# A token-by-token prologue with 14 dummy products ahead of value tile 0, and all token tiles normalised on VectorE

## The chip, the cores and the metric

One Trainium2 chip, eight cores. Each core runs the same program on its own tokens; nothing is exchanged. TensorE (PE) multiplies, ScalarE (ACT) and VectorE (DVE) read PSUM and convert, GpSimd (POOL) works on SBUF only, SyncE (SP) issues the transfers. Each engine runs its instructions in order and waits on semaphores. The metric is the device time in microseconds of the slowest core.

## What is computed

One transformer layer with a gated feed-forward branch. All inputs are as in the reference, cut here to its core:

```python
xn = _layernorm(x)                                    # x: (4, 1024, 512)
qkv = xn @ Wqkv + bqkv                                # 16 heads of 32
scores = einsum('bhid,bhjd->bhij', q, k) / sqrt(32) + alibi_causal_bias
s = (softmax(scores) @ v) @ Wo + bo
gate, up = split(xn @ dequant_fp4(gate_up_packed, gate_up_scales).T)   # 2 x 1408
y = (silu(gate) * up) @ dequant_fp4(down_packed, down_scales).T
g = silu(y / sqrt(mean(y * y) + 1e-6))
out = x + s * g
```

## The kernel before

A core has the 1024 tokens of one batch entry as keys, and four of their eight tiles of 128 tokens as queries and for the feed-forward part. Every operand of TensorE is split in two 16-bit floats: ScalarE writes the high half (line 837 for weights, 844 for token tiles and probabilities, 895 for values), VectorE the low half by a subtraction (lines 997, 1006, 1078), in part GpSimd (524, 532). A product is then three matmuls per 128 rows of the contraction (high x high, high x low, low x high), so 12 matmuls with 512 columns for one tile ("products", line 655).

The program has a prologue and then 64 steps of attention, between whose parts the feed-forward products are laid. The order of the prologue on TensorE is a list, `PROLOGUE` (line 153): ("x", t) turns normalised token tile t by four transposes (line 647) into a PSUM bank, ("v", t) computes the values of tile t (12 products, tile 0 apart at line 693 with the high halves first), ("qk", i) one of three parts of q and k of the first four heads, ("dec", d) four products that turn and scale 4-bit weights (line 676). ScalarE's order follows that list; the order of VectorE and GpSimd is written out by hand. After the list come `scores(0)`, `scores(1)` (line 740) and the first gate product, which waits for the low halves of decodes 0 to 3, all written by GpSimd (line 532).

Ahead of a token tile's transposes stand: the load (SyncE, line 441), the statistics (VectorE, 980 to 986), the power -1/2 (GpSimd, 513), and the normalisation, a subtraction and a multiplication: VectorE (991) for tiles 0 to 4 and 6, GpSimd (518) for tiles 5 and 7. Tiles 2 to 7 are loaded in pairs. Two PSUM banks take turns for the tiles turned, so a tile waits for the low half of the tile two before it; two banks (`work`) take turns for the products.

Before the list TensorE runs 11 matmuls on zeros (line 788), whose results nobody reads. GpSimd's queue after the token tiles: the bias (600), four scale blocks (551), q/k parts 0 and 1 (524), decode 0 (532), q/k part 2, decode 1, a scale block, decode 2, a scale block, decode 3. SyncE issues eight transfers for q and k of the first head as soon as their halves are there (489, 496), and `scores(0)` waits for all eight.

## Time and profile before

| | us |
|---|---|
| three runs | 260.82, 261.91, 300.58 (median 261.91) |
| the profiled execution | 260.92 |
| its longest span, first to last instruction (cores 2 and 3) | 259.1 |
| its shortest span (core 1) | 257.5 |
| TensorE busy on core 3 | 244.0 (94%) |
| VectorE, ScalarE, GpSimd busy on core 3 | 196.2, 175.1, 123.5 |

Times in the rows are counted from the span's start of their core. A row of a timeline is a run of like instructions: start, length, engine, line, operation, output and inputs, count, and in brackets how long the engine had been idle before it and what ended that. "issue" in the brackets is time for which the profile shows no releaser. A duration of matmuls has the time in it that the last one's result needs to come out, so groups overlap by some 0.16 us; two starts give the true distance. PEclk is the granted clock as a share of 2.4 GHz.

### The profile page before, as it was taken

What the parts mean: (1) busy time and instruction counts of PE and PEld (TensorE: products, weight loads), DVE (VectorE), ACT (ScalarE), POOL (GpSimd) and SP (SyncE); (2) the same over time, 40 slices, a digit from 0 to 9 for tenths busy, and PEclk for the clock granted to TensorE, in tenths of its full rate; (3) what the DMA queues carried; (4) which work ended last, traced back from release to release, by engine and by line L of the source; (5) the groups of instructions that cost most, each with busy time, mean ns of one, the idle gap of its engine ahead of it and who ended that gap; (6) DMA issues with size and microseconds to landing.
All of it is one profiled execution on the core that took longest, in us unless ns stands there. A gap on an engine that the chain in (4) does not pass through costs nothing.

```text
span 259.1 us, 5454 instructions; the slowest of 8 cores (257.5 to 259.1 us)
## 1 busy us (share of the span) xinstructions
PE 244.0 (94%) x1931; PEld 144.9 (56%) x1931; DVE 196.2 (76%) x430; ACT 175.1 (68%) x314; POOL 123.5 (48%) x141
## 2 busy tenths in 40 slices
PE   8498989999897999999999999999999999999993
PEld 3143544466564666656666666565666656666541
DVE  4558896677799998777878779897879668777244
ACT  3414457568978798866887887968686668678220
POOL 2013978806757366723145864656141140305782
PEclk9779999999999999999999999999999999999999
DMA  7899101220202020232011020202042110400004
GB/s 189 246 292 298 38 0 51 71 58 6 61 3 62 3 61 4 68 102 52 19 45 42 21 60 5 63 6 58 10 136 100 44 51 13 162 3 1 3 1 162
DMA packets 14763, 17.28 MB, mean 67 GB/s; under 512 B 3088, under 2 KB 9360, under 8 KB 14608
## 3 DMA queue, kind: packets, MB, share of 16 engines
q1 hardware_dynamic: 14736, 16.93, 22.7%
q8 instruction: 16, 0.26, 0.4%
q14 instruction: 11, 0.09, 0.1%
HBM read 9.58 MB, written 1.05 MB: 41 GB/s over the span
## 4 chain that ended last, share of the span: by engine, by line
PE 82%; ACT 5%; issue 4%; DVE 3%; DMA 3%; POOL 1%; SPq 1%; ACTq 0%; DVEq 0%; POOLq 0%
PE work L655 47%; PE pt L647 14%; PE ops L760 7%; PE longs L740 4%; PE pt L676 3%; DMA h_region<-in_wqkv 3%; PE work L693 2%; PE longs L774 2%; PE shorts L740 2%; ACT pt_sb L844 1%; PE work L774 1%; PE shorts L774 1%; POOL wgu_sb L532 1%; ACT wqkv_sb L837 1%; DVE pt_sb L1008 1%
## 5 line engine op out<-in xcount | busy, mean ns | idle before, releaser
L1008 DVE SCALAR_TENSOR_TENSOR pt_sb<-pt,pt_sb 128x512 f16<-128x512 f32 (+1 forms) x96 | 54.9, 598 | 26.9 <-ACT pt_sb L844 26.6
L655 PE MATMUL work<-xT,wgu_sb 128*128 128x512 f16 x264 | 64.5, 379 | 0.3 <-POOL wgu_sb L532 0.3
L844 ACT ACTIVATE pt_sb<-pt 128x512 f16<-128x512 f32 (+1 forms) x96 | 46.5, 517 | 13.5 <-PE pt L647 13.4
L868 ACT ACTIVATE scores_sb<-scores_sb,mn 128x256 f32<-128x256 f32 (+1 forms) x64 | 52.8, 825 | 2.5 <-DVE mn L1062 2.4
L647 PE MATMUL pt<-ident,scores_sb 128*128 128x128 f32 x320 | 46.1, 274 | 0.7 <-ACT x_region L881 0.4
L647 PEld LDWEIGHTS pt<-ident,scores_sb 128*128 128x128 f32 x320 | 37.3, 141 | 12.5 <-issue 3.3
L551 POOL TENSOR_TENSOR x_region<-ident,scales_in 128x512 f16<-128x512 f16 (+2 forms) x36 | 34.5, 969 | 20.4 <-DVE code_bits L1039 14.2
L655 PEld LDWEIGHTS work<-xT,wgu_sb 128*128 128x128 f16 x264 | 23.6, 98 | 21.7 <-issue 0.8
L655 PE MATMUL work<-xT,wqkv_sb 128*128 128x512 f16 x144 | 35.1, 379 | 0.6 <-issue 0.6
L1062 DVE CUSTOM_DVE_ANT_0 scores_sb<-longs,dist 128x1024 f32<-128x1024 f32 (+1 forms) x32 | 34.6, 1082 | 0.0
L655 PE MATMUL work<-wqkv_sb,h_region 128*128 128x512 f16 x132 | 31.4, 379 | 0.0
L760 PEld LDWEIGHTS ops<-vals,pt_sb 128*128 128x128 f16 x640 | 28.0, 97 | 4.5
L760 PE MATMUL ops<-vals,pt_sb 128*128 128x66 f16 x640 | 29.8, 193 | 0.0
L574 POOL TENSOR_TENSOR h_region<-th,h_region 128x512 f16<-128x512 f32 x11 | 12.7, 1158 | 34.5 <-ACT h_region L916 34.5
L655 PE MATMUL work<-wqkv_sb,xT 128*128 128x512 f16 x84 | 19.3, 380 | 1.1 <-DVE xT L1006 1.1
L655 PEld LDWEIGHTS work<-xT,wqkv_sb 128*128 128x128 f16 x144 | 13.1, 98 | 12.9 <-issue 0.8
L524 POOL TENSOR_TENSOR qk_nat<-tf,qk_nat 128x512 f16<-128x512 f32 x12 | 14.8, 1235 | 10.4 <-ACT qk_nat L863 10.4
L655 PEld LDWEIGHTS work<-wqkv_sb,h_region 128*128 128x128 f16 x132 | 12.0, 98 | 11.6
L1062 DVE CUSTOM_DVE_ANT_0 scores_sb<-shorts,dist 128x256 f32<-128x256 f32 (+1 forms) x32 | 17.6, 548 | 0.1
L740 PE MATMUL longs<-k,q 128*128 128x512 f16 x64 | 17.3, 353 | 0.0
L532 POOL TENSOR_TENSOR wgu_sb<-x_region,wgu_sb 128x512 f16<-128x512 f32 (+1 forms) x14 | 15.4, 1099 | 3.6 <-ACT wgu_sb L884 3.6
L562 POOL TENSOR_TENSOR xo<-ored,rsum 128x128 f32<-128x128 f32 x16 | 6.7, 420 | 20.0 <-DVE ored L1071 19.9
(86 smaller groups left out, 335.7 us busy)
## 6 DMA issues: line engine op xcount, KB each, us to landing
k<-qk_nat SPq DMA_DIRECT2D x64, 64.0 KB, 2.0
h_region<-in_wqkv SPq DMA_DIRECT2D x12, 256.0 KB, 7.1
q<-qk_nat SPq DMA_DIRECT2D x64, 32.0 KB, 1.9
x_region<-in_x SPq DMA_DIRECT2D x3, 512.0 KB, 9.5
x_region<-in_wo SPq DMA_DIRECT2D x1, 1024.0 KB, 5.5
x_region<-in_x SPq DMA_DIRECT2D x1, 1024.0 KB, 5.0
out<-x_region SPq DMA_DIRECT2D x4, 256.0 KB, 2.2
code_region<-in_gu_packed SPq DMA_DIRECT2D x1, 704.0 KB, 9.1
```

The costliest lines, as they stand in the source:

```text
L524: nc.gpsimd.tensor_tensor(qk_nat[:, buf, 1, cols], tf[:, i % 2, :], qk_nat[:, buf, 0, cols], ALU.subtract).then_inc(qk_lo, 1)
L532: nc.gpsimd.tensor_tensor(lo, staged[:, n % 2, 0:dec_width(d)], hi, ALU.subtract).then_inc(dec_lo, 1)
L551: nc.gpsimd.tensor_tensor(diag[k % 2][:, q * n * P:(q + 1) * n * P].rearrange("p (b e) -> p b e", b=n), ident16[:, :].unsqueeze(1).broadca ...
L574: nc.gpsimd.tensor_tensor(hT[i][:, 1, :], th[:, i % 2, :], hT[i][:, 0, :], ALU.subtract).then_inc(h_lo, 1)
L647: mm = nc.tensor.transpose(pt[u % 2][:, i * P:(i + 1) * P], source(i), ident[:, :])
L655: mm = nc.tensor.matmul(dst, *terms[i], start=(i == 0), stop=(i == n - 1))
L740: mm = nc.tensor.matmul(slots[s % 2][:, c:e], q4[:, h % 2, i * P:(i + 1) * P], k4[:, h % 2, c:e], start=True, stop=True)
L760: mm = nc.tensor.matmul(dst, pt_sb[:, place, c, b * P:(b + 1) * P], vals[:, t, h, :], start=(t == 0 and c == 0), stop=(t == 2 * i + 1 and ...
L844: nc.scalar.activation(dst, src, ACT.Copy, scale=scale).then_inc(unit_hi, 1)
L868: nc.scalar.activation(scores_of[n], scores_of[n], ACT.Exp, bias=mn[:, s % 4:s % 4 + 1], scale=-1.0).then_inc(exp_done, 1)
L1008: nc.vector.scalar_tensor_tensor(out=dst, in0=src, scalar=scale, in1=hi, op0=ALU.mult, op1=ALU.subtract).then_inc(unit_lo, 1)
L1062: nc.vector.tensor_tensor_reduce(scores_of[n], slots[s % 2][:, 0:WIDTH[n]], dist[:, S - WIDTH[n]:S], -SLOPES[s // QT] / QK_SCALE ** 2, 3e3 ...
```

## The change

One function is edited, in five places.

1. `X_LOADS`: tiles 0 to 5 are loaded one by one, 6 and 7 as a pair. The loads stand at the same place in SyncE's queue, around the first q/k weights. VectorE's statistics and GpSimd's power come one tile at a time with them.
2. `PROLOGUE`: value tile 4 moves ahead of token tiles 6 and 7, value tile 5 ahead of q/k part 1, so decodes 1 and 2 come in a row.
3. TensorE: 14 more matmuls on zeros (`BRIDGE`) behind token tile 1 and ahead of value tile 0.
4. GpSimd normalises nothing; VectorE does tiles 5 and 7 too.
5. ScalarE's and VectorE's orders: the halves of token tiles 0 and 1 come behind value weight block 0 (of four) alone; token tile 2's high half ahead of value tile 1's; the low halves and normalisations are taken tile by tile. `ident16` is cast behind `colb`.

```diff
@@ -103,6 +103,7 @@
 WO_AT = 53
 TAIL_WEIGHTS = [1.0, 1.0]
 WARM_UP = 11
+BRIDGE = 14
 
 
 def gated_attention_ffn(nc, x, wqkv, colb_t, bv, wo, bo, gu_packed, gu_scales, dn_packed, dn_scales,
@@ -119,7 +120,7 @@
     DN_T = D // P
     STEPS = HEADS * QT
 
-    X_LOADS = [(0,), (1,)] + [(t, t + 1) for t in range(2, NT, 2)]
+    X_LOADS = [(t,) for t in range(6)] + [(6, 7)]
     load_of = [j for j, tiles in enumerate(X_LOADS) for _ in tiles]
 
 
@@ -151,7 +152,7 @@
 
 
     PROLOGUE = [("x", 0), ("x", 1), ("v", 0), ("v", 1), ("x", 2), ("x", 3), ("v", 2), ("v", 3), ("x", 4), ("x", 5),
-                ("qk", 0), ("x", 6), ("x", 7), ("v", 4), ("qk", 1), ("dec", 0), ("qk", 2), ("dec", 1), ("v", 5),
+                ("qk", 0), ("v", 4), ("x", 6), ("x", 7), ("v", 5), ("qk", 1), ("dec", 0), ("qk", 2), ("dec", 1),
                 ("dec", 2), ("v", 6), ("dec", 3), ("v", 7)]
     assert first_dec[1] == 4
     PLAN = fill_plan(STEPS, FT, QT)
@@ -452,10 +453,10 @@
             load_x(1)
             sp.dma_start(ident[:, :], ident_t).then_inc(ident_in, 16)
             load_w("v")
-            load_x(2)
-            load_x(3)
+            for j in range(2, 6):
+                load_x(j)
             load_w(0)
-            load_x(4)
+            load_x(6)
             sp.dma_start(col[:, :], col_t).then_inc(small_in, 16)
             sp.dma_start(colb[:, :], colb_t).then_inc(small_in, 16)
             sp.dma_start(gu_in, gu_packed.bitcast(U32)).then_inc(gu_loaded, 16)
@@ -513,11 +514,6 @@
                 nc.gpsimd.tensor_tensor(rstd[:, a:e], base[:, a:e], neghalf[:, 0:e - a],
                                         ALU.pow).then_inc(rstd_done, 1)
 
-            def normalise(t):
-                pool.wait_ge(rstd_done, load_of[t] + 1)
-                nc.gpsimd.tensor_scalar(x_buf[:, t, :], x_buf[:, t, :], mv[:, t, 0:1], rstd[:, t:t + 1],
-                                        ALU.subtract, ALU.mult).then_inc(xn_done[t], 1)
-
             def qk_to_lo(i):
                 buf, cols, _, _ = qk_place(i)
                 pool.wait_ge(qk_hi, i + 1)
@@ -594,8 +590,6 @@
             pool.wait_ge(const_done, 1)
             for j, tiles in enumerate(X_LOADS):
                 token_scales(j)
-                if j >= 3:
-                    normalise(tiles[1])
             pool.wait_ge(bias_in, 16)
             nc.gpsimd.tensor_scalar(bv_sb[:, :], bv_sb[:, :], V_SCALE, None, ALU.mult).then_inc(bias_done, 1)
             for q in range(4):
@@ -788,6 +782,9 @@
                 nc.tensor.matmul(longs[:, 0:512], pt_sb[:, 0, 0, 0:P], pt_sb[:, 0, 0, :], start=True, stop=True)
             pe.wait_ge(ident_in, 16)
             for kind, i in PROLOGUE:
+                if (kind, i) == ("v", 0):
+                    for _ in range(BRIDGE):
+                        nc.tensor.matmul(longs[:, 0:512], pt_sb[:, 0, 0, 0:P], pt_sb[:, 0, 0, :], start=True, stop=True)
                 if kind == "x":
                     pe.wait_ge(xn_done[i], 1)
                     fill_transposes(unit[kind, i], lambda k: x_buf[:, i, k * P:(k + 1) * P], KT)
@@ -930,22 +927,31 @@
 
             act.wait_ge(const_done, 1)
             nc.scalar.activation(mn[:, 0:1], neghalf[:, 0:1], ACT.Exp).then_inc(table_loaded, 1)
-            for k in range(KT - 1):
-                w_to_hi("v", k)
-            for kind, i in PROLOGUE:
+            def prologue_hi(kind, i):
                 if kind == "x":
                     unit_to_hi(unit[kind, i], xT[:, 0, :, i * P:(i + 1) * P], KT * P, KT)
                 elif kind == "dec":
                     dec_to_hi(i)
                 else:
                     first_read(kind, i)
-                if (kind, i) == ("x", 0):
-                    w_to_hi("v", KT - 1)
-                if (kind, i) == ("x", 3):
-                    w_to_hi(0, 0)
-                    w_to_hi(0, 1)
-                elif (kind, i) in (("v", 5), ("v", 6)):
-                    w_to_hi(1, i - 5)
+
+            w_to_hi("v", 0)
+            prologue_hi("x", 0)
+            prologue_hi("x", 1)
+            for k in range(1, KT):
+                w_to_hi("v", k)
+            prologue_hi("v", 0)
+            prologue_hi("x", 2)
+            prologue_hi("v", 1)
+            prologue_hi("x", 3)
+            prologue_hi("v", 2)
+            w_to_hi(0, 0)
+            w_to_hi(0, 1)
+            prologue_hi("v", 3)
+            for item in PROLOGUE[8:]:
+                prologue_hi(*item)
+                if item in (("v", 5), ("v", 6)):
+                    w_to_hi(1, item[1] - 5)
             for s in range(LAST + 1):
                 if s < STEPS:
                     exponent(s)
@@ -1130,39 +1136,43 @@
             normalise(0)
             normalise(1)
             w_to_lo("v", 0)
+            prologue_lo("x", 0)
+            prologue_lo("x", 1)
             w_to_lo("v", 1)
-            prologue_lo("x", 0)
             w_to_lo("v", 2)
             w_to_lo("v", 3)
-            prologue_lo("x", 1)
             token_stats(2)
-            prologue_lo("v", 0)
+            token_stats(3)
             normalise(2)
             normalise(3)
+            prologue_lo("v", 0)
+            token_stats(4)
             prologue_lo("x", 2)
+            token_stats(5)
             prologue_lo("x", 3)
-            token_stats(3)
             prologue_lo("v", 1)
             normalise(4)
-            token_stats(4)
+            normalise(5)
             prologue_lo("v", 2)
             w_to_lo(0, 0)
             w_to_lo(0, 1)
+            token_stats(6)
+            prologue_lo("x", 4)
             prologue_lo("v", 3)
-            prologue_lo("x", 4)
+            normalise(6)
+            normalise(7)
             prologue_lo("x", 5)
-            normalise(6)
-            nc.vector.tensor_copy(ident16[:, :], ident[:, :]).then_inc(ident16_done, 1)
             dve.wait_ge(small_in, 32)
             nc.vector.tensor_tensor(colb[:, :], colb[:, :], col[:, 8:16], ALU.mult).then_inc(colb_done, 1)
+            nc.vector.tensor_copy(ident16[:, :], ident[:, :]).then_inc(ident16_done, 1)
             decode(0, 0)
+            prologue_lo("v", 4)
             prologue_lo("x", 6)
             prologue_lo("x", 7)
             decode(0, 1)
-            prologue_lo("v", 4)
+            prologue_lo("v", 5)
             decode(1, 0)
             decode(1, 1)
-            prologue_lo("v", 5)
             w_to_lo(1, 0)
             prologue_lo("v", 6)
             w_to_lo(1, 1)
```

TensorE from its first instruction on, before. Line 788 are the dummy matmuls, 647 the transposes of tiles 0 and 1, 693 value tile 0, 655 value tile 1.

```order
L788 MATMUL longs<-pt_sb 128x512 x11
L647 MATMUL pt<-ident,x_region 128x128 x8
L693 MATMUL work<-wqkv_sb,xT 128x512 x12
L655 MATMUL work<-wqkv_sb,xT 128x512 x12
L647 MATMUL pt<-ident,x_region 128x128 x8
```

The same place with the change, where the lines are 782, 641, 787 (the new dummies), 687 and 649.

```order
L782 MATMUL longs<-pt_sb 128x512 x11
L641 MATMUL pt<-ident,x_region 128x128 x8
L787 MATMUL longs<-pt_sb 128x512 x14
L687 MATMUL work<-wqkv_sb,xT 128x512 x12
L649 MATMUL work<-wqkv_sb,xT 128x512 x12
```

The 14 dummies stand between the transposes and value tile 0; nothing else has moved there.

ScalarE's first work, before: 837 is a weight block's high half, 844 a token tile's, 895 a value tile's.

```order
L837 ACTIVATE wqkv_sb<-h_region 128x512 x3
L844 ACTIVATE xT<-pt 128x4x128
L837 ACTIVATE wqkv_sb<-h_region 128x512
L844 ACTIVATE xT<-pt 128x4x128
L895 ACTIVATE vals<-work 128x16x32 x2
```

With the change (834, 841, 892):

```order
L834 ACTIVATE wqkv_sb<-h_region 128x512
L841 ACTIVATE xT<-pt 128x4x128 x2
L834 ACTIVATE wqkv_sb<-h_region 128x512 x3
L892 ACTIVATE vals<-work 128x16x32
L841 ACTIVATE xT<-pt 128x4x128
```

Both token tiles stand ahead of weight blocks 1 to 3 and behind block 0.

TensorE at the end of the prologue, before, from the third part of q and k on: 655 is a value tile where `wqkv_sb` stands first behind the arrow, a q/k part where `xT` does; 676 is a decode.

```order
L655 MATMUL work<-xT,wqkv_sb 128x512 x12
L676 MATMUL pt<-x_region,code_bits 128x128 x4
L655 MATMUL work<-wqkv_sb,xT 128x512 x12
L676 MATMUL pt<-x_region,code_bits 128x128 x4
L655 MATMUL work<-wqkv_sb,xT 128x512 x12
L676 MATMUL pt<-x_region,code_bits 128x128 x4
L655 MATMUL work<-wqkv_sb,xT 128x512 x12
L740 MATMUL shorts<-k,q 128x256
```

With the change:

```order
L649 MATMUL work<-xT,wqkv_sb 128x512 x12
L670 MATMUL pt<-x_region,code_bits 128x128 x8
L649 MATMUL work<-wqkv_sb,xT 128x512 x12
L670 MATMUL pt<-x_region,code_bits 128x128 x4
L649 MATMUL work<-wqkv_sb,xT 128x512 x12
L734 MATMUL shorts<-k,q 128x256
```

One value tile has left this stretch for an earlier place, and decodes 1 and 2 stand together; behind the last q/k part TensorE has two value tiles and three decodes to do, not three and three.

## Rows read from the trace of the kernel before

**Rows 1.** Spans and mean granted clock of the cores.

```profile
core 3: 259.1 us, clock 0.986
core 4: 258.9 us, clock 0.991
```

**Rows 2.** TensorE's timeline of core 3, 0 to 56 us.

```profile
6.95 0.66 PE L647 MATMUL pt<-ident,x_region 128*128 128x128 f32 x4 [0.22 <-DVE x_region L991]
11.14 5.30 PE L693 MATMUL work<-wqkv_sb,xT 128*128 128x512 f16 x12 [3.54 <-ACT xT L844]
16.24 2.84 PE L655 MATMUL work<-wqkv_sb,xT 128*128 128x512 f16 x12
...
21.07 5.48 PE L655 MATMUL work<-wqkv_sb,xT 128*128 128x512 f16 x24 [1.12 <-DVE xT L1006]
...
28.00 2.75 PE L655 MATMUL work<-xT,wqkv_sb 128*128 128x512 f16 x12 [0.58 <-issue]
...
31.46 2.75 PE L655 MATMUL work<-wqkv_sb,xT 128*128 128x512 f16 x12
34.05 2.75 PE L655 MATMUL work<-xT,wqkv_sb 128*128 128x512 f16 x12
37.51 0.38 PE L676 MATMUL pt<-x_region,code_bits 128*128 128x128 f16 x4 [0.70 <-issue]
...
48.76 0.27 PE L740 MATMUL shorts<-k,q 128*128 128x256 f16 x1
...
49.77 1.89 PE L655 MATMUL work<-xT,wgu_sb 128*128 128x512 f16 x8 [0.31 <-POOL wgu_sb L532]
```

**Rows 3.** TensorE's timeline of core 4.

```profile
7.66 0.65 PE L647 MATMUL pt<-ident,x_region 128*128 128x128 f32 x4 [0.27 <-DVE x_region L991]
11.84 4.42 PE L693 MATMUL work<-wqkv_sb,xT 128*128 128x512 f16 x12 [3.53 <-ACT xT L844]
16.10 2.75 PE L655 MATMUL work<-wqkv_sb,xT 128*128 128x512 f16 x12
...
48.53 0.27 PE L740 MATMUL shorts<-k,q 128*128 128x256 f16 x1
```

**Rows 4.** ScalarE's timeline of core 3.

```profile
5.44 0.63 ACT L837 ACTIVATE wqkv_sb<-h_region 128x512 f16<-128x512 f32 x1 [3.22 <-DMA h_region<-in_wqkv]
...
11.29 0.63 ACT L837 ACTIVATE wqkv_sb<-h_region 128x512 f16<-128x512 f32 x1 [0.21 <-DMA h_region<-in_wqkv]
...
20.56 1.16 ACT L837 ACTIVATE wqkv_sb<-h_region 128x512 f16<-128x512 f32 x2
...
40.52 0.78 ACT L856 ACTIVATE tf<-work,colb,col 128x512 f32<-128x512 f32 x1 [1.10 <-PE work L655]
41.33 0.62 ACT L863 CAST qk_nat<-tf 128x512 f16<-128x512 f32 x1
```

**Rows 5.** GpSimd's timeline of core 3.

```profile
42.02 1.16 POOL L524 TENSOR_TENSOR qk_nat<-tf,qk_nat 128x512 f16<-128x512 f32 x1 [1.00 <-ACT qk_nat L863]
...
44.28 1.04 POOL L551 TENSOR_TENSOR x_region<-ident,scales_in 128x512 f16<-128x512 f16 x1
```

**Rows 6.** VectorE's timeline of core 3: a normalisation, two steps of decoding.

```profile
5.37 0.54 DVE L991 TENSOR_SCALAR x_region<-x_region,mv,rstd 128x512 f32<-128x512 f32 x1
...
34.04 0.28 DVE L1036 TENSOR_SCALAR code_bits<-code_region 128x256 uint32<-128x256 uint32 x1
...
37.59 1.26 DVE L1039 SCALAR_TENSOR_TENSOR code_bits<-raised,code_bits 128x256 uint32<-128x256 uint32 x1
```

**Rows 7.** SyncE's timeline of core 3.

```profile
42.45 2.43 SPq L496 DMA_DIRECT2D k<-qk_nat  x4
```

**Rows 8.** The page's part 6: output, count, KB each, median us to landing.

```profile
k<-qk_nat SPq DMA_DIRECT2D x64, 64.0 KB, 2.0
```

**Rows 9.** ScalarE's timeline of core 4.

```profile
9.39 1.91 ACT L837 ACTIVATE wqkv_sb<-h_region 128x512 f16<-128x512 f32 x3 [7.17 <-DMA h_region<-in_wqkv]
```

**Rows 10.** Core 6, one microsecond: the five engines' busy time, granted clock, DMA.

```profile
8.00:9.00 1.00, 0.72 (x4) 0.32 (x2) 0.34 (x1) 0.12 (x1) 0.00 (x0) 0.52 0.81 160
```

## The prediction, made before the changed kernel ran

> **What bounds the kernel now.** I read the spans of the cores first, then TensorE's timeline over the first 56 us, then the timelines of the engines that it waits for. TensorE is nearly always busy from 50 us on, and the time ahead of that differs from core to core. On core 3 the first score product starts at 48.76 us of a span of 259.1 [rows 1, 2]: 210.34 us remain. On core 4 it is 48.53 of 258.9, 210.37 us [rows 1, 3]. So whatever the prologue gives or takes goes into the span one to one, and the slowest core counts. The profiled run took 260.92 us, 1.82 more than its longest span.
>
> In the prologue of core 3 [rows 2] TensorE is through with token tile 1 at 6.95 + 0.66 = 7.61 us and stands idle for 3.54 us. Value tile 0 (line 693) then takes from 11.14 to 16.24, 5.10 us for 12 products. The same 12 at full clock take 34.05 - 31.46 = 2.59 us, 0.216 us each. The profile grants 0.50 in such a stretch, that is 1.2 GHz for 2.4. Further waits stand at 21.07 (1.12 us, VectorE's low halves of token tile 3), at 28.00 (0.58, the first q/k weights' low halves, which VectorE ends just before it), at 37.51 (0.70, GpSimd's scales) and at 49.77 (0.31, the low half of the last decoded weights on GpSimd). "issue" as the releaser at two of them hides that.
>
> **The change part by part, on core 3.**
> *ScalarE's order.* The halves of token tiles 0 and 1 now come behind weight block 0 alone, not behind blocks 0 to 2. In the trace of before ScalarE waits for block 0 until 5.44 and for block 3 until 11.29 [rows 4]; the tiles' transposes are there at 6.7 and 7.6, so their high halves are done by 8.3, in idle time. Cost nothing here. They are now queued behind block 0's load, though, and ahead of blocks 1 to 3, which matters on a core where block 0 is late (below).
> *The 14 dummy products.* They follow tile 1's transposes: 7.4 + 14 x 0.216 = 10.4 us at full clock. At the low clock they would take 14 x 5.10/12 = 5.95 us, to 13.4; that is the other bound. I take the first, since the transposes before them already run near the full rate. They lie in the idle stretch, and value tile 0 needs weight block 3 anyway, which ScalarE has ready at 11.29 + 0.63 = 11.92. Then 9 products remain (the fourth, and eight with a low half): 9 x 0.216 = 1.94 us. Value tile 1 starts at 13.9 where it was 16.24: **2.3 us gained**, if the clock holds.
> *The order behind it.* From value tile 1 to the first score TensorE took 48.76 - 16.24 = 32.52 us, of which the three waits above are 2.40; one more, ahead of value tile 3, is hidden in the 24 products of 5.48 us, where two groups need 2.75 + 2.59: 0.14. So 29.98 us are work, and the work is the same. The wait behind token tile 3 stays at 1.2, since it is one transpose, ScalarE's half and VectorE's half in a row, whatever lies ahead. Value tile 3's wait goes, and that for the q/k weights goes too: VectorE has their low halves at about 23.8, TensorE comes at about 24.9. The scales' wait shrinks but stays: GpSimd waits for tile 7's transposes, lays four scales (1.04 us each [rows 5]), and VectorE's last codes fall now beside such a scale. Beside GpSimd an operation on the codes takes 1.26 us where it takes 0.28 alone [rows 6]; half a microsecond of such company costs 0.36. With it the wait is 0.3 us. So TensorE is at the first score after 30.0 + 1.2 + 0.3 = 31.5 us, at **45.4 us** where it was 48.76, 3.4 us earlier.
> The Trainium skill (SBUF — State Buffer, "SBUF: two separate sides") has VectorE and GpSimd take a shared pair of ports as an exclusive lock, the loser blocked for the whole instruction. The trace agrees in kind (0.28 against 1.26); by the lock the codes would wait for the scale beside them to end, 0.5 us and not 0.36, and the sum would be 0.14 later.
> *What gates the first gate product.* It needs four decoded tiles' low halves from GpSimd. The last q/k product ends at 13.9 + 8 x 2.6 + 6 x 0.44 + 0.22 + 1.5 of waits + 0.2 of switches = 39.3 us; ScalarE then needs 0.80 and 0.62 [rows 4]; it is 40.8. GpSimd then has one q/k half, three decoded halves and two scales to do in a row (the order now puts decodes 1 and 2 together and so binds GpSimd, not TensorE): 4 x 1.15 + 2 x 1.0 [rows 5] = 6.6 us. **Gate product at 47.5 us**, where it was 49.77. So of the 3.4 us gained 1.1 are given back: a new wait of 1.5 us stands ahead of the gate, and core 3 nets 2.3. What TensorE needed there before was 0.31.
> *q and k.* The first score needs eight transfers; the last four issues took 2.43 us [rows 7] and one lands after 2.0 us [rows 8]. GpSimd frees the second half at 38.7; eight issues bring the last one to 43.0, landed at 45.1: level with TensorE, cost 0 to 0.5 us, and the gate wait covers it.
> *VectorE's eight normalisations.* Two more at 0.54 us each [rows 6], in stretches where it waits for ScalarE; GpSimd is rid of its two. I count nothing for both: tiles 6 and 7 are ready at 27.2 and wanted at 30. *Single loads* move the same bytes in the same place; tile 2 lands sooner by half a pair, and nobody waits for it.
>
> **The slowest core.** On core 4 block 0 arrives late: ScalarE starts on it at 9.39 [rows 9]. In the new order it does block 0, two token halves and blocks 1 to 3 from there, 5 x 0.53 + 0.63 (0.53 apart by the pair of 1.16 [rows 4]) = 3.3 us, to 12.7. Value tile 1 starts at 12.7 + 1.94 = 14.6 where it was 16.10 [rows 3], a gain of 1.5. The rest nets nothing, as on core 3: 258.9 - 1.5 = 257.4 us. Cores 2 and 3, the slowest now, come to about 256.8. So the longest span is **257.4**, 1.7 less than 259.1; bounds are 2.3 (if the late core gains as core 3) and 1.0. With the 1.82 outside: 260.92 - 1.7 = 259.2 us. The median of the runs shown is 261.91, 1.0 above the profiled one. I put the forecast 0.3 above the sum for this: **259.5 us**.
>
> **Rivals.**
> *A, the forecast: clock holds, gate bound by GpSimd.* 259.5, own range 258.3 to 260.5. Chance 0.55.
> *B, the clock falls at the new wait.* Ahead of the gate TensorE is idle for some 1.5 us in a stretch of 2.1. On core 6 of the trace the granted clock is down to 0.52 between 8 and 9 us although TensorE is busy for 0.72 of it [rows 10], so a full idle gap of 3.5 us isn't needed. Against it: the waits of 1.12 us at 21.07 never did it. Price: core 4's value tile 0 lay in one low stretch and took 16.10 - 11.84 = 4.26 for 2.59 [rows 3], 1.67 us. If it hits the slowest core, 259.5 + 1.7 = 261.2; if another, about 260.5. Chance 0.25. The Trainium skill (TensorE: Matmul & The Clock Gate, "Part 1: The HAM clock gate") says that idle time drops the array to half rate and that only sustained work restores it. That is B's mechanism, and by it alone the sum would be B's 261.2.
> *C, the transfers decide.* Block 3 lands as late as before or a little later on some core, and block 0 too; then the saved order saves 1 us or less: 260.4 to 261. Chance 0.12.
> *D, slower.* The dummies meet a low clock on the slowest core: 5.95 us from 8.3 (core 4's tile 1 is done then [rows 3]) hold value tile 0 until 14.3, and if the clock is still low there its 12 products take 5.1 more: value tile 1 at 19.4 for 16.1, +3.3 us, 264. It decides from the point at which the dummies end behind 13.5. The transposes at 0.66 us for four speak against it. Chance 0.05, and 0.03 that the changes in order do nothing.
>
> **How the numbers follow.** The range takes in A with its bounds, B and most of C: 258.2 to 261.5. Under 2% (5.2 us) a change can hardly be told from none by these measurements. A gain over 2% needs the prologue to lose 5 us, more than the idle 3.5 plus the clock's 2.5 can give with the new wait: 0.02. A loss over 2% needs D and more: 0.02. Within: 0.96.
>
> **What would show it.** Right: granted clock 1.00 from 5 to 45 us on all cores, line 687 in under 3.7 us, value tile 1 at 13.5 to 14.7, the first score near 45.4, a wait of over 1 us ahead of the first gate product ended by GpSimd's line 528, and about 210 us from there on. Wrong: a clock row of 0.50 behind 45 us (B), value tile 1 later than 15 us on some core (C, D), or a wait at token tile 6 or value tile 4 ended by VectorE, which would mean that its eight normalisations cost something after all.

## The result, and the profile after

The changed kernel takes 261.13 us where the kernel before takes 261.89 (medians of 20 runs each). The ratio is 0.9975, 95% interval 0.9968 to 0.9982: 0.7 us faster, a quarter of a per cent, where 2.4 us were forecast. The profiled execution took 260.59 us, the one before 260.92. In some executions one or more pairs of cores are held at a lower clock (0.81 for some 159 us in the two profiled ones, e3 and e6) and take about 277 us or more; these are not counted below, and they are 20 of 81 executions of the kernel before and e5, 11 of 66 of the kernels with the dummies and the new order, and 24 of 28 of those with the dummies and the old order (e3, e6, e7, e11).

The spans of the cores after [rows 1]:

```profile
core: us from the first to the last instruction, mean granted TensorE clock
core 0: 258.3 us, clock 0.993
...
core 3: 258.8 us, clock 0.991
core 4: 256.5 us, clock 1.000
...
core 7: 258.6 us, clock 1.000
```

The low clock of the prologue is gone, yet four cores (0, 3, 5 and 6) have a clock under 1 again; three of them, at 258.7 to 258.8 us, are the longest. Cores 1 and 2 took 257.5 and 258.0 with whole clock. TensorE's timeline of core 3 after, to be held against [rows 2]:

```profile
7.64 3.18 PE L787 MATMUL longs<-pt_sb 128*128 128x512 f16 x14
10.67 0.81 PE L687 MATMUL work<-wqkv_sb,xT 128*128 128x512 f16 x3
11.74 2.12 PE L687 MATMUL work<-wqkv_sb,xT 128*128 128x512 f16 x9 [0.26 <-ACT wqkv_sb L834]
13.69 2.75 PE L649 MATMUL work<-wqkv_sb,xT 128*128 128x512 f16 x12
...
18.39 5.34 PE L649 MATMUL work<-wqkv_sb,xT 128*128 128x512 f16 x24 [1.07 <-DVE xT L1012]
...
36.16 0.38 PE L670 MATMUL pt<-x_region,code_bits 128*128 128x128 f16 x4 [0.33 <-issue]
...
45.03 0.28 PE L734 MATMUL shorts<-k,q 128*128 128x256 f16 x1
...
48.00 2.51 PE L649 MATMUL work<-xT,wgu_sb 128*128 128x512 f16 x8 [2.26 <-POOL wgu_sb L528]
```

The dummies run at full clock (3.18 us for 14), value tile 1 starts at 13.69 for 16.24, the first score at 45.03 for 48.76. Then TensorE stands for 2.26 us where it stood for 0.31. What the clock does there, for a core on which it falls and one on which it doesn't (busy time of the engines, PEclk, DMA):

```profile
core 0: us, PE busy (x) PEld busy (x) DVE busy (x) ACT busy (x) POOL busy (x), PEclk, DMA share, GB/s
47.00:51.00 4.00, 3.33 (x9) 1.21 (x10) 0.50 (x2) 1.15 (x1) 2.51 (x3) 0.57 0.29 70
...
core 4: us, PE busy (x) PEld busy (x) DVE busy (x) ACT busy (x) POOL busy (x), PEclk, DMA share, GB/s
47.00:51.00 4.00, 3.54 (x18) 1.81 (x19) 1.43 (x6) 2.00 (x3) 2.31 (x3) 1.00 0.25 62
```

In the same 4 us core 0 gets through 9 matmuls at a mean clock of 0.57, core 4 through 18 at 1.00: behind the wait core 0 is at the lower level of 1.2 GHz. The Trainium skill's rule cited in the prediction (TensorE: Matmul & The Clock Gate, "Part 1: The HAM clock gate"), that idle time drops the array to half rate, is what happened on core 0, and not on core 4.

From the gate product on a core needs 209.09 to 209.20 us with whole clock and 210.67 to 210.80 where it fell, 1.6 us more on the mean. So each span is a sum of three stretches, and the table gives them as means over the cores of each profiled execution; the ratio is to the kernel before, from all its executions that are counted. "Fallen" counts the cores that need over 210.6 us behind the gate.

| kernel | value tile 1 starts | to gate product | from there | fallen | mean span | longest | ratio, 95% |
|---|---|---|---|---|---|---|---|
| before | 15.64 | 33.46 | 209.33 | 0 of 8 | 258.4 | 259.1 | 1 |
| after | 13.90 | 34.30 | 209.94 | 4 of 8 | 258.1 | 258.8 | 0.9975 [0.9968, 0.9982] |
| e1, 10 fillers at the gate | 14.18 | 34.97 | 209.14 | 0 of 8 | 258.3 | 259.5 | 0.9971 [0.9956, 0.9986] |
| e9, 6 fillers | 13.87 | 34.35 | 209.17 | 0 of 8 | 257.4 | 259.1 | 0.9951 [0.9932, 0.9970] |
| e12, one more scale | 13.97 | 35.34 | 210.52 | 6 of 8 | 259.8 | 262.2 | 1.0071 [1.0043, 1.0099] |
| e2, scales last | 14.17 | 32.77 | 209.17 | 0 of 8 | 256.1 | 256.6 | 0.9900 [0.9878, 0.9923] |
| e10, the same again | 13.99 | 32.76 | 209.30 | 0 of 8 | 256.0 | 257.8 | 0.9916 [0.9884, 0.9948] |
| e5, before, scales last | 16.23 | 33.56 | 209.29 | 0 of 8 | 259.1 | 259.8 | 1.0003 [0.9976, 1.0031] |
| e4, no dummies | 16.00 | 34.45 | 210.17 | 5 of 8 | 260.6 | 262.4 | 1.0097 [1.0069, 1.0125] |
| e7, before and dummies | 14.14 | 33.70 | 209.31 | 0 of 8 | 257.1 | 258.2 | 0.9922 [0.9884, 0.9960] |
| e11, old order | 14.09 | 33.83 | 209.28 | 0 of 8 | 257.2 | 258.3 | none |
| e8, GpSimd normalises | 14.14 | 34.31 | 209.62 | 2 of 8 | 258.1 | 259.1 | none |

Before to after: 1.74 us gained ahead of value tile 1, 0.84 lost up to the gate, 0.61 lost behind it. 0.29 are left of 1.74 in the mean span.

### The profile page after: what moved, and what is told of

Read it like the earlier page. It is cut to its first block, busy times and chain, and to the rows that moved or that the text cites. A ratio compares the mean times of both kernels' runs of the same rounds, so it can differ in the third digit from the quotient of the medians.

```text
span 258.8 us, 5488 instructions; the slowest of 8 cores (256.5 to 258.8 us)
## 1 busy us (share of the span) xinstructions
PE 245.3 (95%) x1945; PEld 146.2 (56%) x1945; DVE 197.0 (76%) x434; ACT 175.3 (68%) x314; POOL 119.6 (46%) x141
## 4 chain that ended last, share of the span: by engine, by line
PE 82%; ACT 4%; issue 3%; DVE 3%; DMA 3%; POOL 2%; SPq 1%; POOLq 0%; ACTq 0%; DVEq 0%
PE work L649 47%; PE pt L641 15%; PE ops L754 7%; PE longs L734 4%; DMA h_region<-in_wqkv 3%; PE pt L670 3%; PE longs L768 2%; PE shorts L734 2%; POOL wgu_sb L528 1%; ACT pt_sb L841 1%; PE work L768 1%; PE shorts L768 1%; ACT tf L853 1%; PE work L687 1%; POOL x_region L547 1%
## 5 line engine op out<-in xcount | busy, mean ns | idle before, releaser
L649 PE MATMUL work<-xT,wgu_sb 128*128 128x512 f16 x264 | 65.5, 383 | 2.3 <-POOL wgu_sb L528 2.3
## 6 DMA issues: line engine op xcount, KB each, us to landing
h_region<-in_wqkv SPq DMA_DIRECT2D x12, 256.0 KB, 7.4
x_region<-in_x SPq DMA_DIRECT2D x6, 256.0 KB, 7.9
out<-x_region SPq DMA_DIRECT2D x4, 256.0 KB, 2.1
```

Of the source, the lines that this page charges most:

```text
L649: mm = nc.tensor.matmul(dst, *terms[i], start=(i == 0), stop=(i == n - 1))
```

## The experiments

**What the wait at the gate costs.** GpSimd's timeline of core 3 after, as in [rows 5], and VectorE's beside it:

```profile
40.68 1.38 POOL L520 TENSOR_TENSOR qk_nat<-tf,qk_nat 128x512 f16<-128x512 f32 x1 [0.98 <-ACT qk_nat L860]
42.02 1.15 POOL L528 TENSOR_TENSOR wgu_sb<-x_region,wgu_sb 128x512 f16<-128x512 f32 x1
43.13 1.03 POOL L547 TENSOR_TENSOR x_region<-ident,scales_in 128x512 f16<-128x512 f16 x1
44.13 1.61 POOL L528 TENSOR_TENSOR wgu_sb<-x_region,wgu_sb 128x512 f16<-128x512 f32 x1
45.70 1.04 POOL L547 TENSOR_TENSOR x_region<-ident,scales_in 128x512 f16<-128x512 f16 x1
46.70 1.16 POOL L528 TENSOR_TENSOR wgu_sb<-x_region,wgu_sb 128x512 f16<-128x512 f32 x1
```

```profile
40.36 0.68 DVE L1003 SCALAR_TENSOR_TENSOR wqkv_sb<-h_region,wqkv_sb 128x512 f16<-128x512 f32 x1
44.04 0.68 DVE L1003 SCALAR_TENSOR_TENSOR wqkv_sb<-h_region,wqkv_sb 128x512 f16<-128x512 f32 x1
```

Six operations run without a gap from 40.68 to 47.86, and the gate product starts 0.14 later. e1_fill and e9_fill6 leave this row as it is and keep TensorE at work beside it:

```diff
             scores(1)
+            pe.wait_ge(*bank_free(("gate", 0)))
+            for _ in range(FILL):            # 10 in e1_fill, 6 in e9_fill6
+                nc.tensor.matmul(bank_of(("gate", 0))[:, :], pt_sb[:, 0, 0, 0:P], pt_sb[:, 0, 0, :], start=True, stop=True)
```

> The changed kernel with 10 more dummy products between the second score product and the first gate product, in the bank that the gate product will write. No work is moved. Theory T (the gain is lost because TensorE's wait of 2.2 us ahead of the first gate product lets the clock fall on about half of the cores, and the slowest of eight is always one of them): granted clock 0.996 or more on every core, the gate product at 48.0 us as before, because GpSimd still ends last; the span of the slowest core about 257.6 to 258.2 where the changed kernel has 258.8 to 259.6; time 259.6 to 260.0, ratio to the kernel before 0.991 to 0.993. Rival C (late weight transfers on the slowest core decide): the clock is whole too, but the time stays at 261.1 or near it, ratio 0.997. Rival V (the eight normalisations on VectorE cost it): no change, 261.1.

> The changed kernel with 6 dummy products between the second score and the first gate product, where the first experiment had 10 and overshot: there they ended at 48.79 us on core 0, while GpSimd's fourth decoded half was there at 48.1. Six take 1.3 us of the wait of 2.2 and cannot delay the gate product. Theory: they do nothing but keep TensorE working, so the clock stays whole on all cores, the stretch from value tile 1 to the gate stays 34.3 us, the gate comes at 47.5 to 49.4, and the slowest span is 257.4 to 258.6 as on the changed kernel's cores whose clock held: median 259.3 to 260.0, ratio 0.990 to 0.993. Rival: a remaining wait of 0.9 us still drops the clock on some cores (209.1 us behind the gate on some, 210.7 on others): 261.1. Second rival: the clock isn't what costs; 210.7 us behind the gate on some cores with a clock that is whole.

TensorE on core 0 of e1_fill:

```profile
46.08 0.28 PE L735 MATMUL shorts<-k,q 128*128 128x256 f16 x1 [0.85 <-DMA k<-qk_nat]
...
46.63 2.32 PE L800 MATMUL work<-pt_sb 128*128 128x512 f16 x10
48.79 1.89 PE L650 MATMUL work<-xT,wgu_sb 128*128 128x512 f16 x8
```

and on core 3 of e9_fill6:

```profile
45.41 0.28 PE L735 MATMUL shorts<-k,q 128*128 128x256 f16 x1 [0.53 <-DMA k<-qk_nat]
...
45.96 1.46 PE L800 MATMUL work<-pt_sb 128*128 128x512 f16 x6
47.89 1.89 PE L650 MATMUL work<-xT,wgu_sb 128*128 128x512 f16 x8 [0.47 <-POOL wgu_sb L529]
```

With ten, no core of the profiled execution falls, but the gate product now follows the fillers: 34.97 us from value tile 1 for 34.30, and the kernel is no faster than the changed one (0.991 to 0.993 was expected). With six, GpSimd ends the wait again on core 3 (0.47 us left), the mean stretch is 34.35, all eight cores need 209.08 to 209.28 behind the gate, and the ratio is 0.9951 [0.9932, 0.9970] for 0.9975: the fallen clock costs 1.6 us on a core that it hits and, as far as two intervals that just touch can say, some 0.24% of the kernel. Over all counted executions, a core has a mean clock of 0.993 or less 74 times out of 152 in the changed kernel, 3 times out of 88 in e1 and 4 times out of 72 in e9. The gain of e9 is less than was expected (0.990 to 0.993), as another core becomes the slowest. Core 4 of e9_fill6 is the longest, 259.1 us:

```profile
6.90 0.63 PE L642 MATMUL pt<-ident,x_region 128*128 128x128 f32 x4 [1.48 <-DVE x_region L1001]
...
8.54 4.62 PE L788 MATMUL longs<-pt_sb 128*128 128x512 f16 x14
13.00 2.75 PE L688 MATMUL work<-wqkv_sb,xT 128*128 128x512 f16 x12
```

Its token tile 0 was late, TensorE stood for 1.48 us, and the 14 dummies took 4.62 us instead of 3.18: they met a low clock and held value tile 0 until 13.00, where core 3 after has it at 10.67. That is rival D on one core, at a price of 2 us, since the clock was whole again for value tile 0. The same befell one core each in the profiled executions of e3, e8 and e10.

In both runs the scores also waited for a transfer of k (0.85 and 0.53 us), which the changed kernel doesn't do, and in e1_fill this is why the fillers ran over. On each of its eight cores the gate product starts 2.71 us behind the first score; with the score at the changed kernel's 31.37 us from value tile 1 that makes 34.08, ahead of GpSimd's 34.30. SyncE's k issues on core 0, of the changed kernel and of e1_fill:

```profile
40.84 2.49 SPq L497 DMA_DIRECT2D k<-qk_nat  x4
```

```profile
41.40 3.25 SPq L498 DMA_DIRECT2D k<-qk_nat  x4
```

These four issues take 2.43 to 2.50 us on the eight cores of the changed kernel and 2.92 to 3.75 us in e1_fill and e9_fill6. Between 38 and 47 us every core of these two also shows one transfer of the instruction queue, which no core of the changed kernel has there. That the one delays the other is likely but not shown.

*The other way round*, e12_one_more_scale lengthens the wait by one scale on GpSimd:

```diff
-            dec_to_lo(3)
             lay_scales(1, 2)
+            dec_to_lo(3)
```

> The changed kernel with one more scale tile (the third of block 1) ahead of the fourth decoded tile on GpSimd: the suspected wait, longer by one scale of 1.03 us. Theory: the stretch from value tile 1 to the gate is 34.30 + 1.03 = 35.3 us on all cores, the wait ahead of the gate 3.2 us, and the clock falls there on all eight cores, where it fell on half of them: behind the gate 210.7 us or more on each. Slowest span 258.8 + 1.0 = 259.8 to 260.4, median 262.0 to 262.8, ratio 1.000 to 1.004. Rival: GpSimd's row isn't what the gate waits for (a transfer or ScalarE is): the stretch stays at 34.3, median 261.1. Second rival: the clock falls by chance and not by the length of the wait: 209.1 us behind the gate still on half of the cores.

The gate products of its cores 0 and 7 (two timelines of TensorE; first the one that fell):

```profile
49.58 2.47 PE L649 MATMUL work<-xT,wgu_sb 128*128 128x512 f16 x8 [3.19 <-POOL wgu_sb L528]
```

```profile
49.16 1.89 PE L649 MATMUL work<-xT,wgu_sb 128*128 128x512 f16 x8 [3.25 <-POOL wgu_sb L528]
```

The stretch is 35.34 us, 1.04 more, as GpSimd's row says. Six cores fall (all eight were expected), core 1 for longer than the others: it needs 212.0 us behind the gate. The ratio, 1.0071, is worse than expected (1.000 to 1.004) for that core. So the wait is GpSimd's, and a longer one did not make the fall certain. That it makes it more frequent, 6 of 8 cores for 11 of 24 at 2.2 us, is likely but too few cores to show.

**Where the wait comes from.** e2_scales_last, and e10 again in more rounds, take the two scales out of GpSimd's row:

```diff
-            lay_scales(1, 0)
             dec_to_lo(2)
-            lay_scales(1, 1)
             dec_to_lo(3)
-            lay_scales(1, 2)
-            lay_scales(1, 3)
+            for q in range(4):
+                lay_scales(1, q)
```

> The changed kernel with GpSimd's four scale blocks of the second batch laid behind the low half of decode 3, where two of them stood between decodes 1, 2 and 3. Theory T: GpSimd's row of work ahead of the gate loses 2.0 us, the gate product comes at 46.4 us (then bound by ScalarE's halves of decode 3, at 45.1) for 48.0, the wait there is 0.6 to 0.8 us, no core's clock falls; slowest span 255.8 to 256.6, time 257.7 to 258.4, ratio 0.984 to 0.987. If only the wait counts and not the clock: 259.5, ratio 0.991. Rival C or V: 261.1, ratio 0.997. If the second batch's scales come too late for its first decode (57 us before), a new wait there gives part of it back.

> The changed kernel with all four scale tiles of block 1 behind the fourth decoded tile on GpSimd, as in the second experiment (259.55 us, ratio 0.990), in more rounds: the best version found. Theory: the same stretch of 32.75 us from value tile 1 to the gate, clock whole, spans 255.4 to 256.9, median 258.4 to 259.6, ratio 0.987 to 0.991. Rival: the first result was a lucky chip, with value tile 1 late on no core; then some core has it at 15.1 or later, a span of 257.1, and the median is 259.5 to 260.

GpSimd on core 3 of e2_scales_last, and then TensorE:

```profile
42.84 2.26 POOL L528 TENSOR_TENSOR wgu_sb<-x_region,wgu_sb 128x512 f16<-128x512 f32 x2
45.94 1.15 POOL L528 TENSOR_TENSOR wgu_sb<-x_region,wgu_sb 128x512 f16<-128x512 f32 x1 [0.84 <-ACT wgu_sb L879]
```

```profile
47.24 1.89 PE L647 MATMUL work<-xT,wgu_sb 128*128 128x512 f16 x8 [0.69 <-DVE vals L1082]
```

GpSimd now waits for ScalarE (0.84 us) in front of the last decoded half: its own row isn't the bound any more. (TensorE's row names a value half of VectorE, which ends at about the same time; GpSimd's half ends at 47.09, and the gate product follows 0.15 later, as it does in the changed kernel.) The mean stretch is 32.77 us, 1.53 less; the wait is 0.69 and no core falls. At 0.9900 and 0.9916 it is the fastest version tried, 0.8 to 1.0% under the kernel before. Both are worse than was expected (0.984 to 0.987, then 0.987 to 0.991): the rival of e10 took place, with value tile 1 of its core 4 at 15.81 and a span of 257.8, where the dummies met the low clock. The same edit on the kernel before is e5_before_scales_last:

> The kernel before with one edit: GpSimd lays the four scale tiles of block 1 behind the fourth decoded tile, not between the decoded tiles. It is the control of the second experiment: in the changed kernel that edit took 1.55 us off the stretch from value tile 1 to the first gate product and, by keeping the clock, 1.6 us more on the cores whose clock had fallen. Theory: in the kernel before TensorE stands only 0.31 us ahead of the gate, on all cores, since GpSimd's row is hidden behind q/k work; the edit takes away 0.3 us at most, the clock does not fall there, and the sum is 260.9 - 0.3 = 260.6 for a profiled run, 261.6 as median (ratio 0.997 to 1.000). Rival: the two scales hold the kernel before as much as the changed one, somewhere in front of the first score (VectorE beside GpSimd), and the edit alone brings over 1 us: 260.5 or less as median. Shown by: the stretch from value tile 1 to the gate product, 33.46 us on core 3 before.

It changes nothing (33.56 for 33.46, ratio 1.0003), as the theory had it: there each scale lies in time that GpSimd spends waiting for ScalarE. In the kernel before, on core 3, the third and the fourth decoded half:

```profile
45.66 1.23 POOL L532 TENSOR_TENSOR wgu_sb<-x_region,wgu_sb 128x512 f16<-128x512 f32 x1 [0.33 <-ACT wgu_sb L884]
...
48.47 1.15 POOL L532 TENSOR_TENSOR wgu_sb<-x_region,wgu_sb 128x512 f16<-128x512 f32 x1 [0.59 <-ACT wgu_sb L884]
```

The new order of TensorE is what has put the scales on the path, and e6_old_order and e11_old_order_again show it from the other side. Each is the changed kernel with the old list, and VectorE's order with it:

```diff
-                ("qk", 0), ("v", 4), ("x", 6), ("x", 7), ("v", 5), ("qk", 1), ("dec", 0), ("qk", 2), ("dec", 1),
+                ("qk", 0), ("x", 6), ("x", 7), ("v", 4), ("qk", 1), ("dec", 0), ("qk", 2), ("dec", 1), ("v", 5),
```

> The changed kernel with the old order of the later prologue: value tile 4 behind token tile 7 and value tile 5 behind the second decoded tile, on TensorE, ScalarE and VectorE; all else (dummies, loads, the early order, eight normalisations on VectorE) stays changed. Theory: the 0.8 us that the stretch from value tile 1 to the gate grew (33.5 us before, 34.3 after, on every core) come from the new order, which puts decoded tiles 1, 2 and 3 close together ahead of the gate, so that GpSimd's row ends late. With the old order the stretch is 33.5 again, the gate product comes 0.8 earlier, the wait ahead of it is about 1 us or less and the clock falls on fewer cores: median 259.5 to 260.5, ratio 0.990 to 0.995. Rival 1: GpSimd's row hangs on the end of the q/k products, which both orders share; then the stretch stays at 34.3, the wait at 2.2 and the clock falls as before: 261.1. Rival 2: the old order brings back a wait of its own ahead of the scales or of value tile 4 of 0.5 to 1 us, which feeds into the first score and shortens the wait at the gate by as much: gate as in the changed kernel or 0.3 earlier, whole clock, 260 us.

> The changed kernel with the old order of value tiles 4 and 5 and the decoded tiles, as in the sixth experiment, where six undisturbed cores had spans of 256.7 to 257.5 us with whole clock, 33.8 us from value tile 1 to the gate and 1.02 from the first score to it. Theory: without disturbed cores its slowest span is 257.0 to 258.0 us, median 258.9 to 259.8, ratio 0.989 to 0.992; level with the kernel before plus the dummies alone (0.992). So the new order is worth less than nothing: it turns short waits in front of the scores, which the clock survives, into one of 2.2 us, which it doesn't. Rival: the old order's shorter wait is chance, the clock falls on some core of most runs, and it comes to 260.5 to 261.

TensorE on core 5 of e11, then GpSimd:

```profile
28.68 0.63 PE L641 MATMUL pt<-ident,x_region 128*128 128x128 f32 x4 [0.93 <-DVE xT L1012]
...
35.34 0.38 PE L670 MATMUL pt<-x_region,code_bits 128*128 128x128 f16 x4 [0.85 <-issue]
...
46.59 0.27 PE L734 MATMUL shorts<-k,q 128*128 128x256 f16 x1
...
47.61 1.89 PE L649 MATMUL work<-xT,wgu_sb 128*128 128x512 f16 x8 [0.32 <-POOL wgu_sb L528]
```

```profile
43.49 1.23 POOL L528 TENSOR_TENSOR wgu_sb<-x_region,wgu_sb 128x512 f16<-128x512 f32 x1 [0.33 <-ACT wgu_sb L881]
...
46.30 1.16 POOL L528 TENSOR_TENSOR wgu_sb<-x_region,wgu_sb 128x512 f16<-128x512 f32 x1 [0.59 <-ACT wgu_sb L881]
```

Two waits stand ahead of the first score (0.93 ahead of token tile 7, which neither the kernel before nor the changed one has, and 0.85 for the scales); it is 1.44 us later counted from value tile 1 (32.81 for 31.37). The gate product is nonetheless 0.47 earlier (33.83 for 34.30), since GpSimd waits for ScalarE twice and its scales cost nothing. The wait at the gate is 0.32, and none of the 14 cores of the two profiled executions that are not at 0.81 falls. Their spans are 256.5 to 258.3; two executions of e11, 260.12 and 259.27 us, are counted and none of e6, so there is no ratio. This is in the main the second rival of e6. The order accounts for 0.47 of the 0.84 us that were lost up to the gate. The other 0.37 (33.83 for the 33.46 of the kernel before) stay with the old order and lie ahead of the score (32.81 for 32.44).

**What each part is worth.** e3_before_bridge and e7_before_bridge_again put only the dummies into the kernel before, e4_no_bridge takes only them out of the changed one (`BRIDGE = 0`):

```diff
             for kind, i in PROLOGUE:
+                if (kind, i) == ("v", 0):
+                    for _ in range(BRIDGE):
+                        nc.tensor.matmul(longs[:, 0:512], pt_sb[:, 0, 0, 0:P], pt_sb[:, 0, 0, :], start=True, stop=True)
```

> The kernel before with the 14 dummy products ahead of value tile 0 and nothing else: the old order, loads in pairs, two normalisations on GpSimd. Theory T: the clock holds, value tile 0 takes 2.6 to 3.4 us for 5.1, value tile 1 starts at about 14.0 on core 3's pattern for 16.2; GpSimd's work ahead of the gate is not in a row there, it waits for ScalarE between decodes, so the gate wait stays near 0.3 us and no clock falls: slowest span 257.0 to 257.8, time 259.2 to 260.2, ratio 0.990 to 0.993, better than the whole change. Rival C: 261, ratio 0.997. Rival O (the new order is needed for the gain, the dummies alone bring nothing): ratio 1.000.

> The kernel before with 14 dummy products ahead of value tile 0, as in the third experiment, which gave 280.0 us with cores 2 to 5 at a granted clock of 0.81 for 159 us, while its other cores had spans of 256.6 to 258.2 us. Theory: the level of 0.81 is a state of the chip that this program met by chance or more often; cores without it have value tile 1 at 13.9 to 15.5, the stretch from there to the gate at 33.5 to 33.8, and spans of 256.6 to 258.2, so a run in which no core meets it takes about 258.2 + 1.8 = 260.0 us: the dummies alone give as much as the whole change (261.1) or more. Rival: the dummies in the old order bring the level of 0.81 every time (a steady load from 8 us on at full clock), and all runs take 279 to 280 us again. Second rival: the cores without it fall to half clock at the gate, as in the changed kernel: 261 to 262 us.

> The changed kernel without its 14 dummy products: the new order, loads and normalisations alone. Theory T: TensorE is idle from 7.6 to about 10, the clock falls there, value tile 0 runs at the low level for the most part and ends at about 15 to 16, 1.5 to 2 us later than in the changed kernel; the gate wait is the same as there (2.2 us), and so may be a second fall: time 262.5 to 263.2, ratio 1.002 to 1.005, slower than before. Rival O (the dummies bring nothing, the order does it): 261.1, ratio 0.997.

e3 took 279.2 to 280.2 us in each of its six executions; in the profiled one cores 2 to 5 were at 0.81, and the other four had spans of 256.6 to 258.2. The profiled execution of e7 is a whole one. Its core 5:

```profile
14.07 2.75 PE L656 MATMUL work<-wqkv_sb,xT 128*128 128x512 f16 x12
...
47.60 1.89 PE L656 MATMUL work<-xT,wgu_sb 128*128 128x512 f16 x8 [0.31 <-POOL wgu_sb L533]
```

The dummies alone bring value tile 1 to 14.14 on the mean of the cores for 15.64, and a ratio of 0.9922 [0.9884, 0.9960]: there they gain more than the whole change. Behind the gate nothing falls. But the ratio rests on two executions, 260.01 and 259.72 us; the other six of e7 took 279.4 to 297.3. So e7's first rival, 0.81 every time, is refuted only by two of 14 executions of this kernel. Why stays open, and as measured the dummies alone are no version to use.

Without them (e4) the changed kernel is slower than the one before, by 1.0% (ratio 1.0097, expected 1.002 to 1.005); TensorE on core 3:

```profile
12.32 4.74 PE L687 MATMUL work<-wqkv_sb,xT 128*128 128x512 f16 x10 [2.38 <-ACT wqkv_sb L834]
16.86 3.16 PE L649 MATMUL work<-wqkv_sb,xT 128*128 128x512 f16 x12
...
51.56 3.36 PE L649 MATMUL work<-xT,wgu_sb 128*128 128x512 f16 x8 [2.24 <-POOL wgu_sb L528]
```

It loses at both ends, and on the same cores: the five that fall at the gate (3.36 us for 1.89) are the five with value tile 1 latest, at 16.19 to 16.86. The loads one by one, and ScalarE's and VectorE's early order, bring nothing that can be seen: e11, which has them, and e7, which hasn't, have mean spans of 257.2 and 257.1, one profiled execution each.

e8_gp_norm gives tiles 5 and 7 back to GpSimd, in the changed kernel:

```diff
             for j, tiles in enumerate(X_LOADS):
                 token_scales(j)
+                if j >= 5:
+                    normalise(tiles[-1])
```

> The changed kernel with token tiles 5 and 7 normalised by GpSimd again, all else as changed: it undoes the edit that the change is named after. In the kernel before GpSimd took 2.36 and 2.56 us for one such tile, VectorE 0.54. Theory: VectorE has idle time in both stretches, and GpSimd is through with its two before its first scales, for which it waits 3.2 us in the changed kernel: neither side is on the path, value tile 1 to first score stays 31.35 and to the gate 34.30, median 261.1 within 0.4, ratio 0.996 to 0.999. Rival: tile 7 is late by GpSimd's 2.5 us against 0.54 (its reciprocal roots come at 25.4 + 0.7, so it is ready at 28.7, and the transposes want it at about 29) and VectorE's halves beside GpSimd take longer (0.28 us alone, 1.26 beside it for the codes): first score 0.5 to 1.5 later, 261.5 to 262.5 us.

GpSimd on its core 0, the first of two such operations:

```profile
20.08 2.10 POOL L519 TENSOR_SCALAR x_region<-x_region,mv,rstd 128x512 f32<-128x512 f32 x1
```

From value tile 1 to the first score it takes 31.37 us, to the gate 34.31: the changed kernel's numbers to 0.01. Two cores fell, and the profiled run took 260.90, the one execution of its four that is counted. Who normalises these two tiles doesn't matter for the time.

## Why the prediction was wrong, step by step

**What held.** The time, 261.13, lies in the stated range of 258.2 to 261.5; the gain of 0.7 us is under a third of the forecast one. The prologue's gain goes into the span one to one. The dummies lie in idle time at full clock (10.67 for value tile 0 on core 3), value tile 1 was put at 13.9 (13.69), the wait behind token tile 3 at 1.2 (1.07), that for the scales at 0.3 (0.33), and the waits at value tile 3 and the q/k weights went. First score: 45.4 forecast, 45.03 measured. The eight normalisations cost nothing (e8). The gate is bound by GpSimd, as forecast.

**The term that was mis-sized: GpSimd's row, and with it the "new wait of 1.5 us".** The row was put at 6.6 us from 40.8 and the gate at 47.5. The row began at 40.68 and took 7.18. Two halves lay beside VectorE's subtraction for weights: 1.38 and 1.61 for 1.15. So the gate came at 48.00, the score 0.4 earlier than forecast, and the wait was 2.26. The prediction had priced such company for VectorE's codes and left it out for GpSimd. By the exclusive lock of the Trainium skill (SBUF — State Buffer, "SBUF: two separate sides") an estimate for the second of the two is 1.15 + 0.59 = 1.74, with their overlap of 0.59; the trace has 1.61, so it agrees in kind again, not in full. The company that was priced came as put, 0.32 us for 0.36 (line 1042 at 32.38 took 0.60 for 0.28), though its 0.28 and 1.26 of [rows 6] are two different operations: line 1039, which takes 1.26 beside GpSimd, takes 0.42 alone.

**The step that failed: "clock holds" as the likeliest case.** Rival B, with a chance of 0.25, took place: its price was put at 1.67 us (1.6 measured) and its time at 261.2 (261.13). That the time fits so closely is luck in part: B's sum had the slowest core's value tile 1 at 14.6 and 33.6 us from there to the gate (47.5 - 13.9); core 3, the longest after, has 13.69 and 34.31. The prediction held against B that waits of 1.12 us never did it. The kernel before has a longer one, past the 56 us that the prediction looked at. TensorE on its core 3:

```profile
79.72 0.38 PE L676 MATMUL pt<-x_region,code_bits 128*128 128x128 f16 x4 [1.64 <-DVE wgu_sb L1008]
```

All eight cores have this wait of 1.64 us, at a granted clock of 1.00 before and behind it. So for a wait of 1.5 us, as forecast, the rows spoke for A even more than was said, though no run has such a wait at the gate. It was the longer wait, 2.2 us from the mis-sized row, that the clock did not always survive. And the chance made nothing of the time being that of the slowest of eight. Of 24 cores with this wait, in the profiled executions of the changed kernel, e4 and e8, 11 fell; with near a half each, one of eight is all but sure to. In each of the 19 counted executions of the changed kernel the slowest core has a mean clock of 0.993 or less.

**The slowest core otherwise.** It was put at 257.4, from block 0's late load on core 4. Cores with whole clock after are at 256.5 to 258.0, but core 7 is at 258.6: value weight block 3 landed late there (rival C on one core). ScalarE's row:

```profile
12.46 0.63 ACT L834 ACTIVATE wqkv_sb<-h_region 128x512 f16<-128x512 f32 x1 [1.67 <-DMA h_region<-in_wqkv]
```

So even with the clock kept at the gate, the slowest core can come in near 259: in the nine counted executions of e9 its span is 257.7 to 259.2. One profiled execution shows eight draws of such lateness, and the forecast took each core's own as fixed.

**The order behind value tile 1.** "The work is the same" was right for TensorE and missed GpSimd: the saved waits ahead of the score (1.07 us on the mean of the cores, 32.44 to 31.37) were all given back at the gate, and 0.84 more. The prediction had 1.1 given back out of 3.4, and a net nothing for the order. Without the two scales in GpSimd's row (e2) the stretch is 32.77, 0.69 less than before.

## What to carry to other kernels

Short waits spread along a queue can be better than one long wait: moving work forward past the point where another engine is the bound only gathers them, and TensorE's clock may not survive the sum: 1.64 us in one piece it survived on every core here, 2.2 us on about half. Before an order is changed on the engine that waits, lay the row of the engine that feeds it end to end, with its optional work (here two scales) last. Where each core can meet a penalty by chance, judge it for the slowest of all of them.

## What the runs showed of the hardware

- A wait of 2.2 us in a row of full work dropped the granted clock on 11 of 24 cores, one of 3.2 us on 6 of 8. A wait of 1.64 us near 79 us, on the 106 cores of all profiled executions that are not at 0.81, dropped it on none. What sorts cores with the same wait isn't settled.
- What dummies cost depends on the clock that they start at: 14 of them took 3.18 us at full clock and 4.62 us on core 4 of e9, where the clock had fallen ahead of them. Of the 88 cores with dummies in the profiled executions, four met that.
- GpSimd and VectorE slow each other by less than their overlap: on core 3 after, GpSimd's halves took 1.38 and 1.61 us for 1.15 alone, beside VectorE subtractions of 0.68 that overlapped them by 0.36 and 0.59; VectorE's line 1042 took 0.60 beside a scale for 0.28 alone.
